# Row layout for the stages between a graph kernel's third, fourth and fifth products and its maximum

### What is the reference?

```python
x = layernorm(x + L0(x))   # three GIN layers, then unit length
x = layernorm(x + L1(x))   # mean over edges, two linear layers
x = layernorm(x + L2(x))   # mean over edges, two linears, batchnorm, relu, + x
x = layernorm(x + L3(x))   # weighted maximum, weighted mean, linears

# the ends of the first three, and the start of the fourth
z = relu(batchnorm(z @ W1[2] + b1[2]));  z = z @ W2[2] + b2[2]          # L0
return z / maximum(norm(z, axis=-1), 1e-12)
h = relu(agg @ W1.T + b1);  return h @ W2.T + b2                        # L1
return relu(batchnorm(agg @ W_l.T + b_l + x @ W_r.T)) + x               # L2
feat = relu(node_features @ W_pool + b_pool);  msg = feat[src] * w      # L3
neigh = segment_max(msg, dst)
```

### What was edited?

- After the third, fourth and fifth products, the last linear layer of each stage (`L0_W2_2`, `L1_W2`, and an identity that only turns, for the third) is made by TensorE directly in row layout, one tile of 125 nodes at a time.
- Biases are three bf16 parts of one row, added into the same sum by matmuls with a row of ones. The residual of the second and third stages is added there as well, from the three bf16 parts that the product used (with twice the identity in the third).
- The unit length of the first stage is a Square with its sum on ScalarE, a root, a maximum and a reciprocal of five columns, and one VectorE instruction per tile that scales and adds the residual. The residual rows are loaded from memory during the third product.
- ScalarE normalises, with scale and bias per row, and makes the first bf16 part. VectorE takes the statistics and makes the other two parts.
- The pooled product, with its bias, is made in rows, its relu is taken by VectorE, and SyncE stores it to `table` from two buffers.
- The usual and the general path part once, after the first two layers, on ScalarE, VectorE and TensorE.

The core of the diff (declarations and the general path are left out):

```diff
+        def dve_split_biases(dve):
+            dve.wait_ge(bias_in, 16)
+            nc.vector.tensor_scalar(ident_2, ident[:, :], 2.0, None, ALU.mult)
+            nc.vector.tensor_copy(bias_parts[0], bias_raw).then_inc(bias_split, 1)
+            dve.wait_ge(bias_split, 1)
+            nc.vector.tensor_tensor(out=bias_raw, in0=bias_raw, in1=bias_parts[0], op=ALU.subtract).then_inc(bias_split, 1)
+            dve.wait_ge(bias_split, 2)
+            nc.vector.tensor_copy(bias_parts[1], bias_raw).then_inc(bias_split, 1)
+            dve.wait_ge(bias_split, 3)
+            nc.vector.tensor_tensor(out=bias_parts[2], in0=bias_raw, in1=bias_parts[1], op=ALU.subtract
+                                    ).then_inc(bias_split, 1)
...
+        def add_bias(to, which):
+            for p in range(3):
+                last = nc.tensor.matmul(to, ones_h[0:1, 0:TN], bias_parts[p][:, which * D:(which + 1) * D],
+                                        start=False, stop=(p == 2))
+            return last
+        def add_rows(to, eye, tile):
+            for p in range(3):
+                nc.tensor.matmul(to, eye[0:TN, 0:TN], xpart[p][0:TN, tile, :], start=False, stop=False)
...
+        def pe_back(pe, s, c, ps, free):
+            pe.wait_ge(y_normed, NBLK * s + c + 1)
+            if free:
+                pe.wait_ge(y_kept, free)
+            for t in range(TPB):
+                last = nc.tensor.transpose(ps[:, t, :], ST[c % 2][0:TN, t, :], ident[0:TN, 0:TN])
+            last.then_inc(y_back, 1)
...
+        def pe_unit_rows(pe):
+            def rows(c):
+                pe.wait_ge(aff_done, 2 * NBLK + c + 1)
+                if c > 1:
+                    pe.wait_ge(y_summed, c - 1)
+                for t in range(TPB):
+                    nc.tensor.matmul(y_tile(c, t), A[:, node_cols(c, t)], wt["L0_W2_2"], start=True, stop=False)
+                    last = add_bias(y_tile(c, t), 0)
+                last.then_inc(y_made, 1)
+            pe.wait_ge(bias_split, 4)
+            rows(0)
+            rows(1)
+            for c in range(NBLK):
+                pe_back(pe, 0, c, back_ps[c % 2], max(c - 1, 0))
+                if c + 2 < NBLK:
+                    rows(c + 2)
+            pe.wait_ge(y_kept, NBLK)
...
+        def pe_mean_rows(pe):
+            def rows(c):
+                pe.wait_ge(lin_taken, 5 * NBLK + c + 3)
+                if c > 1:
+                    pe.wait_ge(y_normed, NBLK + c - 1)
+                for t in range(TPB):
+                    nc.tensor.matmul(y_tile(c, t), B[:, node_cols(c, t)], wt["L1_W2"], start=True, stop=False)
+                    add_rows(y_tile(c, t), ident_h, c * TPB + t)
+                    last = add_bias(y_tile(c, t), 1)
+                last.then_inc(y_made, 1)
+            rows(0)
+            rows(1)
+            for c in range(NBLK):
+                pe_back(pe, 1, c, back_ps[c % 2], NBLK + c - 1)
+                if c + 2 < NBLK:
+                    rows(c + 2)
+            pe.wait_ge(y_kept, 2 * NBLK)
...
+        def pe_pool_rows(pe):
+            def rows(c):
+                pe.wait_ge(aff_done, 3 * NBLK + c + 1)
+                if c > 1:
+                    pe.wait_ge(y_normed, 2 * NBLK + c - 1)
+                for t in range(TPB):
+                    nc.tensor.matmul(y_tile(c, t), A[:, node_cols(c, t)], ident[:, :], start=True, stop=False)
+                    for p in range(3):
+                        last = nc.tensor.matmul(y_tile(c, t), ident_2[0:TN, 0:TN], xpart[p][0:TN, c * TPB + t, :],
+                                                start=False, stop=(p == 2))
+                last.then_inc(y_made, 1)
+            def pooled(c):
+                pe.wait_ge(y_kept, 2 * NBLK + c + 1)
+                if c:
+                    pe.wait_ge(pool_taken, c)
+                for t in range(TPB):
+                    to = pool_ps[0:TN, t * 128:(t + 1) * 128]
+                    nc.tensor.matmul(to, X[:, node_cols(c, t)], wt["L3_W_pool"], start=True, stop=False)
+                    last = add_bias(to, 2)
+                last.then_inc(pool_made, 1)
+            rows(0)
+            rows(1)
+            for c in range(NBLK):
+                pe_back(pe, 2, c, back_ps[0], 2 * NBLK + c)
+                if c + 2 < NBLK:
+                    rows(c + 2)
+                if c:
+                    pooled(c - 1)
+            pooled(NBLK - 1)
+            pe.wait_ge(pool_taken, NBLK)
...
+        def act_root(act, s, c):
+            b = c % 2
+            act.wait_ge(row_var, NBLK * s + c + 1)
+            nc.scalar.activation(row_sd[0:TN, b, :], row_mv[0:TN, b, :, 1], ACT.Sqrt, bias=eps_bn[0:TN, :]
+                                 ).then_inc(row_rooted, 1)
+        def act_normalize(act, s, c, split=True):
+            b = c % 2
+            act.wait_ge(row_inverse, NBLK * s + c + 1)
+            if split and s and c > 1:
+                act.wait_ge(y_rest, NBLK * s + c - 1)
+            for t in range(TPB):
+                last = nc.scalar.activation(ST[b][0:TN, t, :], y_tile(c, t) if s else ST[b][0:TN, t, :], ACT.Identity,
+                                            bias=row_mv[0:TN, b, t, 0:1], scale=row_sd[0:TN, b, t:t + 1])
+            last.then_inc(y_normed, 1)
+            if split:
+                act.wait_ge(y_normed, NBLK * s + c + 1)
+                nc.scalar.activation(xpart[0][0:TN, c * TPB:(c + 1) * TPB, :], ST[b][0:TN, :, :], ACT.Copy
+                                     ).then_inc(y_hi, 1)
+        def act_keep_x(act, s, c):
+            act.wait_ge(y_back, NBLK * s + c + 1)
+            nc.scalar.activation(X[:, c * BLK:(c + 1) * BLK].rearrange("p (j n) -> p j n", j=TPB),
+                                 back_ps[0 if s == 2 else c % 2], ACT.Copy).then_inc(y_kept, 1)
...
+        def act_unit_rows(act):
+            def measure(c):
+                act.wait_ge(y_made, c + 1)
+                for t in range(TPB):
+                    last = nc.scalar.activation(squares[c % 2][:, t, :], y_tile(c, t), ACT.Square,
+                                                accum_out=length[c % 2][:, t:t + 1])
+                last.then_inc(sq_ready, 1)
+                act.wait_ge(sq_ready, c + 1)
+                nc.scalar.activation(length[c % 2], length[c % 2], ACT.Sqrt, bias=zero_c[0:TN, :]).then_inc(y_rooted, 1)
+            act.wait_ge(bn_coef, 5)
+            for c in range(3):
+                act_affine_chunk(act, A, c)
+            measure(0)
+            for c in range(NBLK):
+                if c + 1 < NBLK:
+                    measure(c + 1)
+                act_root(act, 0, c)
+                if c:
+                    act_keep_x(act, 0, c - 1)
+                if c + 3 < NBLK:
+                    act_affine_chunk(act, A, c + 3)
+                act_normalize(act, 0, c)
+            act_keep_x(act, 0, NBLK - 1)
+        def act_mean_rows(act):
+            for c in range(NBLK):
+                act_root(act, 1, c)
+                if c:
+                    act_keep_x(act, 1, c - 1)
+                act_normalize(act, 1, c)
+            act_keep_x(act, 1, NBLK - 1)
+        def act_pool_rows(act):
+            act.wait_ge(bn_coef, 6)
+            for c in range(3):
+                act_affine_chunk(act, B, c)
+            for c in range(NBLK):
+                act_root(act, 2, c)
+                if c:
+                    act_keep_x(act, 2, c - 1)
+                if c + 3 < NBLK:
+                    act_affine_chunk(act, B, c + 3)
+                act_normalize(act, 2, c, split=False)
+            act_keep_x(act, 2, NBLK - 1)
...
+        def dve_measure(dve, s, c):
+            b = c % 2
+            for t in range(TPB):
+                last = nc.vector.bn_stats(row_stats[0:TN, b, t, :], y_tile(c, t) if s else ST[b][0:TN, t, :])
+            last.then_inc(row_measured, 1)
+            dve.wait_ge(row_measured, NBLK * s + c + 1)
+            if c > 1:
+                dve.wait_ge(y_normed, NBLK * s + c - 1)
+            for t in range(TPB):
+                last = nc.vector.bn_aggr(row_mv[0:TN, b, t, :], row_stats[0:TN, b, t, :])
+            last.then_inc(row_var, 1)
+        def dve_coefficients(dve, s, c):
+            b = c % 2
+            dve.wait_ge(row_rooted, NBLK * s + c + 1)
+            y_after(dve, nc.vector.reciprocal(row_sd[0:TN, b, :], row_sd[0:TN, b, :]))
+            nc.vector.scalar_tensor_tensor(out=row_mv[0:TN, b, :, 0], in0=row_mv[0:TN, b, :, 0], scalar=-1.0,
+                                           in1=row_sd[0:TN, b, :], op0=ALU.mult, op1=ALU.mult).then_inc(row_inverse, 1)
+        def dve_split_chunk(dve, s, c, rest):
+            at = slice(c * TPB, (c + 1) * TPB)
+            dve.wait_ge(y_hi, NBLK * s + c + 1)
+            nc.vector.tensor_tensor(out=rest, in0=ST[c % 2][0:TN, :, :], in1=xpart[0][0:TN, at, :], op=ALU.subtract
+                                    ).then_inc(y_rest, 1)
+            dve.wait_ge(y_rest, NBLK * s + c + 1)
+            y_after(dve, nc.vector.tensor_copy(xpart[1][0:TN, at, :], rest))
```

(162 more changed lines are left out.)

102 lines of the change are left out of this document (60 added, 42 removed).

### What did one profiled run look like?

How to read it: one execution, slowest core, us unless ns; L and a number is a source line. 1 busy time by engine, 2 the same in 40 slices (tenths; PEclk the granted TensorE clock), 3 DMA queues, 4 the chain that set the end, 5 groups by cost and what they waited for, 6 DMA issues and landing times. The chain is left out here.

```text
span 5577.1 us, 74665 instructions
## 1 busy us (share of the span) xinstructions
PE 3827.2 (69%) x24908; PEld 2826.3 (51%) x24908; DVE 2157.5 (39%) x6059; ACT 991.8 (18%) x2519; POOL 2451.6 (44%) x2510
## 2 busy tenths in 40 slices
PE   0025656655579997998459985997357776777688
PEld 0013444434456665776237753775345555656566
DVE  6443222223233445886655524002223333333235
ACT  0002323222250002000200010001222222222221
POOL 4665554545400334333323353443365555555550
PEclk9987877777789998999569996998678888889789
DMA  9985666666637897777639942662225554545455
GB/s 374 366 296 210 242 229 225 215 219 218 179 145 247 331 352 242 269 276 276 223 122 365 369 161 71 202 205 89 87 84 193 179 181 171 194 169 205 163 204 181
DMA packets 307303, 1216.94 MB, mean 218 GB/s; under 512 B 86273, under 2 KB 98851, under 8 KB 290811
## 3 DMA queue, kind: packets, MB, share of 16 engines
q1 hardware_dynamic: 143852, 708.79, 35.8%
q10 hardware_dynamic: 83343, 449.86, 22.2%
q0 software_dynamic: 79872, 55.32, 4.2%
HBM read 958.11 MB, written 337.54 MB: 232 GB/s over the span
## 5 line engine op out<-in xcount | busy, mean ns | idle before, releaser
L435 PE MATMUL PS<-PAN,HH 125*128 125x375 bf16 (+1 forms) x10000 | 1834.6, 306 | 489.8 <-issue 381.6
L659 POOL DMA_INDIRECT shares<-dst_f,spare x832 | 812.3, 976 | 1529.9 <-DMA shares<-dst_f,spare 962.0
L435 PEld LDWEIGHTS PS<-PAN,HH 125*128 125x128 bf16 x10000 | 996.8, 100 | 908.8 <-issue 487.5
L369 POOL DMA_INDIRECT PAN<-table,src_i x832 | 820.6, 986 | 764.9 <-ACT BB L1098 380.2
L435 PE MATMUL PS<-PAN,XP 125*128 125x375 bf16 (+1 forms) x5000 | 1114.5, 304 | 36.4 <-issue 36.3
L635 POOL DMA_INDIRECT counts<-val_slot,idx_slot x832 | 805.9, 969 | 683.5 <-ACTq L565 326.8
L435 PEld LDWEIGHTS PS<-PAN,XP 125*128 125x128 bf16 x5000 | 498.4, 100 | 248.8 <-issue 65.7
L562 ACT ACTIVATE X<-PS 125x625 bf16<-125x625 bf16 x500 | 340.1, 694 | 866.7 <-remote 432.6
L445 PE MATMUL PS<-ident_h,PAN 125*125 125x125 bf16 x2500 | 230.4, 243 | 303.3 <-issue 223.7
L445 PEld LDWEIGHTS PS<-ident_h,PAN 125*125 125x125 bf16 x2500 | 200.4, 155 | 339.6 <-issue 242.1
L989 PE MATMUL PS<-ident,BB 128*128 128x128 f32 x832 | 139.9, 323 | 329.5 <-DVE BB L1164 245.2
(11 more groups left out here) (247 smaller groups left out, 3700.0 us busy)
## 6 DMA issues: line engine op xcount, KB each, us to landing
PAN<-counts SPq DMA_DIRECT2D x300, 800.0 KB
counts<-SSB ACTq DMA_DIRECT2D x10, 8000.0 KB
shares<-SSB SPq DMA_DIRECT2D x50, 1600.0 KB
PAN<-counts ACTq DMA_DIRECT2D x100, 800.0 KB
shares<-blank ACTq DMA_DIRECT2D x25, 3200.0 KB, 38.7
XP<-shares SPq DMA_DIRECT2D x50, 1600.0 KB
PAN<-shares SPq DMA_DIRECT2D x50, 1600.0 KB
turned<-X ACTq DMA_DIRECT2D x100, 781.2 KB
```

Source lines behind the costliest of these rows:

```text
L369: nc.gpsimd.indirect_dma_start(out=gbuf[g % 2][:, k, :], out_offset=None, in_=source, in_offset=bass.IndirectOffsetOnAxis(ap=src_i[:, t:t ...
L435: last = nc.tensor.matmul(dense_ps[b][h], xpart[part][0:TN, s * SUBJ + j, :], (turned_tile if scales else panel)[u % NPAN] [0:TN, j, lo:lo ...
L659: nc.gpsimd.indirect_dma_start(out=shares_flat, out_offset=bass.IndirectOffsetOnAxis(ap=share_at[:, t:t + 1], axis=0), in_=share[:, t:t + ...
```

### What were the times without the change?

| what | value |
| --- | --- |
| median of three runs | 5602.52 us |
| the profiled execution's own time | 5579.04 us |
| its span | 5577.1 us |
| TensorE, matmuls | 3827.2 us, 69% |
| VectorE | 2157.5 us, 39% |
| ScalarE | 991.8 us, 18% |
| GpSimd | 2451.6 us, 44% |
| granted TensorE clock, mean | 0.852 |

### What happened to the run time?

Slower: a run takes 0.58% more time than it did.

The changed kernel took 5620.44 us, the median of 35 runs, beside 5583.21 us for the kernel before in as many (the three runs ahead, with their median of 5602.52 us, are among these): a ratio of 1.0058, with a 95% interval of 1.0041 to 1.0074. It is slower by a little over half a per cent, where 5547 us was forecast. The time lies outside the range as well.

The account below looks back on a forecast made before the run. Three stages between long TensorE runs, read as chains of hand-offs with no engine full, were taken to lie wholly on the path. Savings of 50 + 40 - 35 = 55 us bring 5602.5 to about 5547 us, range 5480 to 5605.

Parts of the forecast that it names:

- First stage, forecast 50 us less: Between third and fourth products: ten chunks and a start take about 125 us in place of 175, 50 us less.
- The loop: First stage: turning, rows, squares with sums, root, affine, copy and normalising make a chunk of five tiles cost about 12 us.
- chains of hand-offs: All three stages: no engine is full, so their length comes from engines handing work on and lies wholly on the path.
- Second stage, forecast 40 us less: Between fourth and fifth products: terms overlap better, 7 us a chunk and 85 us in all, 40 us less.
- gaps in which no engine works should shrink: Second stage: less time with every engine idle, given as a further reason for the 40 us less.
- the loop was put at 7 us a chunk: Second stage: estimated chunk cost, with rows waiting for a buffer two chunks back and VectorE keeping only statistics and split.
- The stage before was read as 125 us: Second stage of the kernel before: taken to fill about 125 of the 140 us from 3290.
- Third stage, forecast 35 us more: After the fifth product: a relu before later coefficients puts steps in series, about 11 us a chunk, 125 us for 91.
- The strongest way to no gain: All three stages: TensorE stays at its lower clock, loops of 14, 9 and 15 us, end at about 5610 us.

### Why was the prediction wrong?

The forecast was 55 us less; measured were 37 us more (5620.44 us beside 5583.21, a ratio of 1.0058 with an interval of 1.0041 to 1.0074). By the lengths of the three stages it is 40 us more, 95 us off the forecast: 53 us of these are added standstills of the engines, 42 us savings that the work itself doesn't give.

**The main cause.** In the two stages between the third, fourth and fifth products, the other engines stand still for most of the time in which GpSimd's scatters of the maximum's shares (indirect DMAs) run back to back, 1.26 us apart. The row layout made the work of these stages shorter, but what was saved was lost again to more of this standing still. With the 184 scatters in and beside them left out, the first stage took 206.5 us before the change and 169.6 after it, the second 102.1 and 93.9. With them it is 250.8 and 231.7 us, 147.2 and 174.5 us, as means of three and two profiles. The scatters thus cost the two stages 89 us before the change and 143 after it (53 us more, before rounding). The third stage, which has no scatters, lost another 32 us (121.7 to 153.6) to a relu in the wrong place. The sum, 53 us of added standstills and 32 us of relu, less 37 and 8 us of shorter work, is 40 us, beside the 37 between the medians. Even without the scatters the change as it stands would give 13 us in these stages and not 55.

**First stage, forecast 50 us less, measured 19 less.** The loop was right: about 12 us a chunk was forecast, from turning, rows, squares and normalising in series, and 12.45 us ran. Without the scatters the stage was 37 us shorter than before, so the work itself was mis-sized only by some 13 us. The step that failed is the reading of the idle engines: the forecast called the stages "chains of hand-offs" and never asked what GpSimd did in them, though its own row of the second stage had GpSimd busy for 69.89 of 140 us. In the first stage the scatters cost 44 us before the change and 62 after it, a term that the forecast doesn't have.

**Second stage, forecast 40 us less, measured 27 more.** Two steps failed. That "gaps in which no engine works should shrink" was the wrong way round: they were no hand-offs of the old code, but scatters, which stayed and cost 81 us after the change for 45 before. And the loop was put at 7 us a chunk, where 8.67 ran, because TensorE was full at half its clock. The stage before was read as 125 us, too, where it took 138 in that profile, 36 of them lost to scatters (102.1 us without them). The window of the changed kernel behind the last scatter, and one of the fifth product:

```profile
core 0: us, PE busy (x) PEld busy (x) DVE busy (x) ACT busy (x) POOL busy (x), PEclk, DMA share, GB/s
...
3390.00:3430.00 40.00, 39.98 (x208) 34.62 (x208) 19.12 (x75) 16.13 (x39) 0.00 (x0) 0.50 0.00 1
...
3500.00:3600.00 100.00, 100.00 (x747) 72.15 (x745) 2.61 (x6) 0.00 (x0) 45.68 (x48) 1.00 0.65 205
```

In the first window TensorE is busy for 39.98 of 40 us, at a granted clock of 0.50 (1.2 GHz); in the second for all of 100 us at 1.00 (2.4 GHz). Seven short matmuls a tile, three of them for a bias of one row, are thus paid at the lower clock, and with the turning they are what a chunk takes. The changed kernel without the scatters shows the same loop at both clocks:

```profile
3271.20:3282.40 11.20, 10.11 (x91) 8.62 (x90) 7.87 (x31) 6.78 (x17) 0.00 (x0) 1.00 0.00 1
...
3291.00:3334.00 43.00, 43.00 (x224) 37.18 (x224) 19.12 (x75) 17.35 (x40) 0.00 (x0) 0.50 0.00 1
```

At 1.00 its chunks took 6.0 and 5.2 us; once the clock had fallen to 0.50, 8.67 us. Even with no scatters this stage gains only 8 us.

**Third stage, forecast 35 us more, measured 32 more.** This was right, in size and in mechanism. A relu that waits for the pooled product stood ahead of a later chunk's coefficients and put turning, rows, pooled product, relu, coefficients and normalising in series, 10.9 to 12.4 us a chunk where about 11 were forecast. With the relu moved behind the coefficients alone, a chunk took 7.2 us, the stage 120.8 us, and the kernel 5605.58 us, 0.9994 of the kernel before (0.9958 to 1.0029).

**The strongest way to no gain** was named as a TensorE that stays at its lower clock, with loops of 14, 9 and 15 us and an end at 5610 us. The loops were 12.45, 8.67 and about 11.7 us, so it came true in the second stage alone. That its end, 5610 us, lies near the measured 5620 is luck: it has no scatters in it.

**What stays open** is why the same scatters cost the changed stages more, 143 us for 89, and how much of that is the row layout itself: with other scatters held back, the first stage of the changed kernel lost 44 us in place of 62, no more than before the change. The amount of new code isn't shown to be it: with the old row stages written out as straight code the kernel before took 0.9998 of its time (0.9959 to 1.0036), its second stage took 169.3 us, close to the changed kernel's, and the added gaps stood in loops that had not been touched. That more instructions a chunk must pass while few get through would fit: in the 91 us of scatters in its second stage TensorE of the changed kernel did 119 matmuls, of the 490 that the stage has. That is argued, not shown.

### What carries over to other kernels?

Before a stage with idle engines is rebuilt, look at what the remaining engine does in it: idle time that no instruction of the trace releases is not a chain of hand-offs, and shorter work doesn't shrink it. Leaving out the suspect for one run (here 184 scatters) prices it at once and shows what the rebuilding itself is worth (here 13 us). When a stage is made into a pipeline over chunks, put work that waits for a late product behind the step that the next chunk needs: two lines in another order were worth 33 us here.

### What did the runs show of the hardware?

- Indirect scatters that follow one another every 1.26 us, with little other traffic (DMA share 0.02 to 0.03), hold up TensorE, ScalarE and VectorE, without any semaphore between them: the standstills went when the scatters were left out, and moved with them when they were held back. Windows of the changed kernel over the scatters of the two stages:

```profile
2769.00:2850.00 81.00, 14.29 (x60) 10.72 (x60) 11.37 (x44) 10.34 (x30) 57.80 (x60) 0.50 0.02 1
3297.00:3388.00 91.00, 32.72 (x119) 20.76 (x118) 1.89 (x12) 10.71 (x17) 63.18 (x66) 0.57 0.03 7
```

  In 91 us VectorE got 12 instructions done and ScalarE 17, in part because they wait for TensorE. The engines don't stand all the time: from 2787 to 2802 us all three ran at their usual pace, while the scatters went on 1.26 us apart. Inside the fourth product, where the DMA share is 0.93 and the scatters come 2.8 us apart on average (142 in 397 us), no cost shows: it took 416.7 us in the changed kernel, and 416.6 us in the run with fewer of them (118 in 397 us). Held back to the fifth product, the scatters stalled its end and the stage behind it instead.
- Through what the scatters stall the engines isn't shown. The Trainium skill, "Runtime: NRT & Kernel Launch", section "Instruction fetch mechanics", says that each engine's instructions are refilled by DMA in blocks of 16 KiB, and that the cost of it is mostly hidden. The trace agrees on the blocks for one instruction queue of the changed kernel (135 packets and 2.21 MB, 16 KB each); on the other the packets are of 8 KB (111 and 0.91 MB). That the standing engines were waiting for such a refill, no run here shows, and the record of packets speaks rather against it: from 2800 to 2855 us, while the three engines stand and ScalarE, at 2853.5, goes on again, all 1184 packets are the scatters' own, and none is of an instruction queue.
- TensorE can be full and yet stay at 1.2 GHz: 39.98 of 40 us busy with matmuls of 125 to 128 columns, at a granted clock of 0.50, and 43.00 of 43 us in the run without the scatters, where the clock had been at 1.00 just before.
